# K of both graph attentions spread by one VectorE instruction a chunk; q and v banks swapped; label sums by halves of the chunks

## The chip, the cores and the metric

The kernel runs on one core of a Trainium2 chip. The metric is the device time of one execution in microseconds (us), lower is better. The profile is of one execution; its span runs from the first to the last instruction. The engines are TensorE (PE, with PEld its weight loads), VectorE (DVE), ScalarE (ACT), GpSimd (POOL) and SyncE (SP, which here only issues DMAs).

## What is computed

Four layers act on x of 32 x 32 x 128 (batch, positions, channels): a channel mask, a transformer block, a graph attention layer and a second transformer block with one head. The change lies in the third layer, cut here to its core. It has two graph attentions (d = 0, 1), each of 16 heads of 8 channels, over the first 20 positions as keys:

```
for d in range(2):
    A = adj if d == 0 else adj with its two position axes swapped   # B x 32 x 32 x 11 labels, int
    A = A[:, :, :20, :]
    cond = A.sum(-1)                    # which pairs have an edge
    vb = A @ w_bias + b_bias            # the label bias of a pair
    qh = (x @ Wq[d].T + bq[d]);  kh = (x[:, :20] @ Wk[d].T + bk[d])    # 16 heads of 8
    aff = where(cond > 0, qh . kh / sqrt(8), -9e15) + vb
    out = softmax(aff) @ x[:, :20], then Wout[d], bout[d] by head
output = self_feat + out(d=0) + out(d=1);  x = x + relu(output)
```

## The kernel before

The 1024 rows (32 batch items of 32 positions) are cut into four chunks of 256 rows, c = 0 to 3, each of T = 2 tiles of 128 rows, or CB = 8 batch items. All tensors stay in SBUF; all arithmetic is fp32 but for a few split bf16 constants. Each chunk owns two PSUM tensors, `bank[c][0]` and `bank[c][1]`, of 2 KB a partition, and each has two halves of 256 columns: `a_lo`, `a_hi` (of the first) and `b_lo`, `b_hi` (of the second).

Each engine runs its stages strictly in the order of a written table: `STAGES` gives the order of one chunk's stages on an engine, and `TURNS` a string of digits that says whose turn is next (0 to 3 a chunk, s a shared stage). Nothing is scheduled at run time; an engine waits at a semaphore until its next instruction may start, with all that stands behind it.

The layers go by the index a: a = 0 is the first transformer's attention, a = 1 and 2 are the two graph attentions, a = 3 the last one. For each chunk of a = 0, 1, 2:

- TensorE's stages `qkv` (a, part 0 to 2): q^T into `b_lo`, K^T into `b_hi` (8 items x 32 keys for a = 0, x 20 keys for a = 1, 2), v by two matmuls into `a_lo`. Each part counts up `qkv_mm[c]`.
- `evac_qkv` on ScalarE: q is copied out with scale and bias (L510). K is spread over R = 4 heads of a group by four instructions (L520): copy r holds K where the partition belongs to head r of its group of 32, and zero elsewhere. The mask column `rmask[:, r]` is the instruction's scale and `kbias`, mask times bias, its bias. The result is `kx`, 8 x 4 x kn a partition, which the score matmuls (L1025) stream.
- `evac_values` on VectorE: v is copied out to `vS` (L736), with `v_in[c]` counted up.
- GpSimd's stages v0, v1, v2: v is copied into `vb` in blocks of 32 partitions x 64 elements (L442), 16 copies for a chunk of a = 0 and 1, and 8 of a = 2; the other 8 of a = 2 are DMAs by SyncE. 160 copies in all.
- scores on TensorE into the chunk's two banks, then on VectorE bias (L760), maximum (L768) and subtraction (L772), the exponential on ScalarE (L530), transposes on TensorE (L1038) evacuated by ScalarE (L534), the value matmuls (L1057), and VectorE's L788 and L792.

A graph attention's scores wait for K, q and v of both a = 1 and a = 2 of the chunk, since all of these results pass through the banks that the scores overwrite; the matmuls of a = 2 wait until those of a = 1 are evacuated. Ahead of a chunk's a = 1 stand, on the chunk's way through the engines, the first MLP (TensorE's `up0`, L1067, and `down0`, L1082, ScalarE's gelu, L540), `turn_x1`, `x1t` (a transpose), `rowsum` (two matmuls and VectorE's `zsel`, L877) and `self` (ScalarE's L563 writes the attention's input).

The label sums (stage `edge`) are shared. The label tensor has 352 rows (32 x 11) in `GROUPS` of 128, 128 and 96, turned into fp32 by ScalarE (L501) and multiplied by `wblk` on TensorE (L1101): for each group one matmul for each of the four chunks, chunks 0 and 1 into `edge_sum[0]` = `a_lo[3]`, chunks 2 and 3 into `edge_sum[1]` = `b_lo[3]`. VectorE makes `noedge` (L626) and `edges` (L631) of each half, then one transpose (L637). ScalarE's stage `zero` clears padding (L581, L584, L585) and waits for `edge_mm`, since `pr2` holds the labels till then.

## Time and profile before

| | before |
|---|---|
| device time, median of 3 runs | 151.61 us (151.02 to 152.68) |
| the profiled execution's own time | 151.82 us |
| its span | 150.0 us |
| mean granted TensorE clock | 1.000 |

The profiled execution's time is 1.8 us above its span, and 0.2 us above the median. In the rows further down, an instruction's record is longer than the engine is held by it: two equal neighbours overlap, so the second starts before the first one's record ends.

### The profile page before, as it was taken

To read this page: it belongs to the slowest core of one execution; us is meant where nothing else is said; L and a number is where in the kernel's file an instruction comes from. 1 tells how busy PE (TensorE), PEld (TensorE's weight loads), DVE (VectorE), ACT (ScalarE), POOL (GpSimd) and SP (SyncE) were. 2 spreads that over 40 slices of the span, in tenths; PEclk is the share of its full clock that TensorE was granted. 3 is DMA by queue.
4 is the path that set the end of the run, shared out by engine and by line. 5 is a ranking of instruction groups with operands and counts; after the bars stand their busy time and mean duration, and the time that the engine had idled before them with its cause. 6 is when DMAs were issued, how large, how long until landed. Compare 5 with 4: busy or idle time off the path is not lost.

```text
span 150.0 us, 5700 instructions
## 1 busy us (share of the span) xinstructions
PE 133.3 (89%) x2268; PEld 109.0 (73%) x2268; DVE 112.5 (75%) x400; ACT 105.8 (71%) x226; POOL 67.7 (45%) x228
## 2 busy tenths in 40 slices
PE   7999968788789999999899899896799778989992
PEld 4887856576567888898688786774588566767992
DVE  0588699999699797542483799988799999999331
ACT  2994975799795999999999998443472222894540
POOL 3078874277758701116007888888800512030100
DMA  4999977877740000000200111110000000000004
GB/s 140 295 335 280 398 74 36 44 51 43 40 20 0 4 4 0 2 0 5 17 0 7 13 16 13 17 14 6 4 4 7 0 0 4 0 0 0 4 0 140
DMA packets 14572, 7.64 MB, mean 51 GB/s; under 512 B 9873, under 2 KB 13522, under 8 KB 14546
## 3 DMA queue, kind: packets, MB, share of 16 engines
q1 hardware_dynamic: 13810, 6.99, 27.2%
q8 instruction: 18, 0.29, 0.8%
q10 hardware_dynamic: 736, 0.30, 0.7%
q14 instruction: 8, 0.07, 0.1%
HBM read 5.44 MB, written 0.52 MB: 40 GB/s over the span
## 4 chain that ended last, share of the span: by engine, by line
DVE 29%; ACT 18%; POOL 13%; issue 12%; PE 10%; POOLq 0%; DVEq 0%
POOL vb L442 12%; ACT pr L540 4%; PE bank L1082 4%; ACT kx L520 4%; ACT edgeb L593 3%; DVE pr L772 3%; PE bank L1067 2%; DVE p L843 2%; DVE mx L768 2%; DVE xm L727 2%; DVE st L689 2%; DVE y L792 2%; DVE xn L712 2%; DVE xm L731 2%; DVE rs L788 1%
## 5 line engine op out<-in xcount | busy, mean ns | idle before, releaser
L442 POOL COPY vb<-vS 32x64 f32<-32x64 f32 x160 | 39.8, 249 | 26.9 <-issue 17.3
L415 POOL TENSOR_TENSOR rstd<-var,half 128x2 f32<-128x2 f32 x16 | 11.2, 703 | 37.4 <-DVE var L701 25.4
L520 ACT ACTIVATE kx<-bank,kbias,cst 128x160 f32<-128x160 f32 (+1 forms) x48 | 21.1, 534 | 0.0
L534 ACT ACTIVATE kx<-bank 128x512 f32<-128x512 f32 x24 | 13.6, 597 | 7.0 <-PE bank L1038 6.9
L540 ACT ACTIVATE pr<-bank,col 128x256 f32<-128x256 f32 x32 | 13.8, 480 | 6.1 <-PE bank L1067 6.1
L530 ACT ACTIVATE pr<-pr 128x320 f32<-128x320 f32 (+1 forms) x24 | 12.1, 527 | 7.7 <-DVE pr L772 7.6
L1038 PE MATMUL bank<-cst,pr 128*128 128x128 f32 x96 | 14.3, 281 | 0.6 <-ACT pr L530 0.6
L1025 PE MATMUL bank<-kx,qT 32*32 32x80 f32 (+1 forms) x768 | 12.5, 246 | 2.2 <-issue 1.1
L510 ACT ACTIVATE qT<-bank,bqs 128x256 f32<-128x256 f32 x16 | 7.5, 477 | 8.8 <-PE bank L995 8.8
L1025 PEld LDWEIGHTS bank<-kx,qT 32*32 32x32 f32 x768 | 9.4, 103 | 5.2 <-issue 3.0
L1057 PE MATMUL bank<-vb,kx 128*32 128x36 f32 x768 | 11.1, 201 | 1.4 <-ACT kx L534 0.6
L1038 PEld LDWEIGHTS bank<-cst,pr 128*128 128x128 f32 x96 | 10.4, 141 | 2.4 <-ACT pr L530 1.0
L1057 PEld LDWEIGHTS bank<-vb,kx 128*32 128x32 f32 x768 | 8.8, 111 | 4.4 <-issue 2.9
L916 PE MATMUL bank<-cst,xn 128*128 128x128 f32 x32 | 6.5, 286 | 4.8 <-DVE xn L712 2.0
L760 DVE TENSOR_TENSOR pr<-bank,edgeb 128x320 f32<-128x320 f32 x16 | 7.2, 484 | 3.8 <-PE bank L1025 3.7
L1082 PE MATMUL bank<-w1s,pr 128*128 128x128 f32 x64 | 9.1, 278 | 0.3 <-ACT pr L540 0.3
L923 PE MATMUL bank<-spin 128*128 128x256 f32 x28 | 8.5, 451 | 1.0 <-POOL spin L363 1.0
L916 PEld LDWEIGHTS bank<-cst,xn 128*128 128x128 f32 x32 | 3.8, 141 | 7.1 <-DVE xn L709 2.7
L1067 PE MATMUL bank<-xm,w3s 128*128 128x256 f32 x32 | 8.5, 389 | 0.3 <-DVE xm L731 0.2
L1067 PE MATMUL bank<-xm,w1s 128*128 128x256 f32 x32 | 8.8, 386 | 0.0
L1082 PEld LDWEIGHTS bank<-w1s,pr 128*128 128x128 f32 x64 | 8.2, 191 | 0.8 <-ACT pr L540 0.5
L1082 PE MATMUL bank<-w3s,pr 128*128 128x128 f32 x64 | 8.3, 275 | 0.0
(186 smaller groups left out, 325.3 us busy)
## 6 DMA issues: line engine op xcount, KB each, us to landing
pr<-in_adjT SPq DMA_DIRECT2D x2, 512.0 KB, 6.6
gates<-gaten SPq DMA_DIRECT2D x32, 32.0 KB, 4.1
w1s<-in_w SPq DMA_DIRECT2D x1, 768.0 KB, 10.2
w3s<-in_w SPq DMA_DIRECT2D x1, 640.0 KB, 11.7
vb<-vS SPq DMA_DIRECT2D x32, 8.0 KB, 2.3
out<-xres SPq DMA_DIRECT2D x4, 128.0 KB, 1.9
w2s<-in_w SPq DMA_DIRECT2D x1, 448.0 KB, 12.6
w1s<-in_w SPq DMA_DIRECT2D x1, 384.0 KB, 4.8
```

The costliest lines, as they stand in the source:

```text
L415: pool.tensor_tensor(rstd[c][:, :], var[c][:, :], half[:, :], ALU.pow).then_inc(pool_did[c], 1)
L442: pool.tensor_copy(*value_block(int(name[-1]), c, i, r)).then_inc(vb_pool[c], 1)
L520: last = act.activation(kx[i][c][:, :, r, 0:kn], b_hi[c][:, 0:CB * kn].rearrange("p (b k) -> p b k", k=kn), ACT.Identity, bias=kbias[:, a, ...
L530: act.activation(v, v, ACT.Exp).then_inc(exp_done[c], 1)
L534: act.activation(pT[c][:, i, :], bank[c][i][:, :], ACT.Copy).then_inc(pt_in[c], 1)
L540: act.activation(hid[c][:, i, :], quarter[(i + 2) % 4][c], ACT.Gelu, bias=colof(name, i)).then_inc(gelu_done[c], 1)
L916: last = pe.transpose(dst[:, P * t:P * t + P], src(t), ident)
L1025: last = pe.matmul(bank[c][j // 2][slot:slot + S, R * kn * g:R * kn * (g + 1)], qT[i][c][rows4, S * b:S * b + S], kx[i][c][rows4, b, :, 0: ...
L1038: last = pe.transpose(bank[c][i][:, P * g:P * g + P], w[c][:, i, g, :, :].rearrange("p r k -> p (r k)"), ident)
L1057: last = pe.matmul(bank[c][h][S * b4:S * b4 + S, at:at + VW], pT[c][:, h, P * group + slot:P * group + slot + S], vb[buf(a)][c][:, b4, t, ...
L1067: last = pe.matmul(quarter[(i + 2) % 4][c], w("w1", i), xm[c][:, :], start=True, stop=True)
L1082: last = pe.matmul(b_lo[c][:, P * t:P * t + P], hid[c][:, i, P * t:P * t + P], w("w2", i), start=False, stop=((i, t) == (MLP - 1, T - 1)))
```

## The change

For a = 1 and 2, the q^T matmul writes `a_lo` and the v matmuls write `b_lo`. ScalarE evacuates q as soon as the first of the three parts is done. K is spread by one VectorE instruction, (K + bias) * mask, of 128 x 640, which reads `b_hi` four times over and writes all four copies; it waits for part 3 of `qkv_mm` (v's matmuls), since v shares its bank. Eight such instructions take the place of 32 of ScalarE's. a = 0 keeps its four ScalarE instructions a chunk; `kx` has the copies outermost for all layers now. q of a = 2 waits for q of a = 1, K and v of a = 2 for both K and v of a = 1. The matmuls of the label sums run by halves: all three groups for chunks 0 and 1, then all three for chunks 2 and 3, and VectorE and the turn of chunk 3 wait for their half alone. The tables `STAGES` and `TURNS` have new orders on all engines.

```diff
-                    act.wait_ge(qkv_mm[c], 3 * a + 2)
-                    act.activation(qT[i][c][:, :], b_lo[c], ACT.Identity,
+                    act.wait_ge(qkv_mm[c], 3 * a + (1 if a in (1, 2) else 2))
+                    act.activation(qT[i][c][:, :], a_lo[c] if a in (1, 2) else b_lo[c], ACT.Identity,
...
+            def expand_keys(a, c):
+
+                dve.wait_ge(qkv_mm[c], 3 * a + 3)
+                dve.wait_ge(ld_const, 16)
+                dve.scalar_tensor_tensor(
+                    out=keys(a, c).rearrange("p r b k -> p r (b k)"),
+                    in0=b_hi[c][:, 0:CB * NONGT].unsqueeze(1).to_broadcast([P, R, CB * NONGT]),
+                    scalar=colof("bk2", a - 1), in1=rmask.unsqueeze(2).to_broadcast([P, R, CB * NONGT]),
+                    op0=ALU.add, op1=ALU.mult).then_inc(k_in[c], 1)
...
                         if a == 2:
-                            pe.wait_ge(k_in[c], a)
+                            pe.wait_ge(q_in[c], a)
...
                 elif part == 1:
+                    if a == 2:
+                        pe.wait_ge(k_in[c], a)
+                        pe.wait_ge(v_in[c], a)
...
-                    for cc in CH:
-                        even = S * (1 - cc % 2)
-                        last = pe.matmul(edge_sum[cc // 2], wblk[0:rows, i, even:even + P],
+                    for g, rows in enumerate(GROUPS):
+                        if i == 0:
+                            pe.wait_ge(adj_float, g + 1)
+                        for k in range(2):
+                            cc, even = 2 * i + k, S * (1 - k)
+                            last = pe.matmul(edge_sum[i], wblk[0:rows, g, even:even + P],
```

TensorE, from the mask matmuls (L1091 before, L1111 after) past the label sums (L1101, L1122) to chunk 0's first q, K and v. Before:

```order
L1091 MATMUL bank_1<-cmask,selT 128x128 x6
L1101 MATMUL bank_0<-pr,wblk 128x256 x2
L1101 MATMUL bank_1<-pr,wblk 128x256 x2
L1091 MATMUL bank_1<-cmask,selT 128x128 x2
L916 MATMUL bank_0<-cst,xn 128x128 x2
...
L916 MATMUL bank_0<-cst,xn 128x128 x4
L993 MATMUL bank_1<-xm,w1s 128x256
```

Now:

```order
L1111 MATMUL bank_1<-cmask,selT 128x128 x6
L1122 MATMUL bank_0<-pr,wblk 128x256 x6
L932 MATMUL bank_0<-cst,xn 128x128 x2
L1111 MATMUL bank_1<-cmask,selT 128x128 x2
L1122 MATMUL bank_1<-pr,wblk 128x256 x6
L1011 MATMUL bank_1<-xm,w1s 128x256
L1016 MATMUL bank_1<-xm,w1s 128x256
```

The twelve label matmuls are the same, six and six in place of four and eight; chunk 0's q (L1011) now follows them at once, with the turns of the other chunks (L916, L932) behind it.

ScalarE, from chunk 0's q of a = 1 on (`qT_0`; `pr` from a bank is a gelu, `xm` is `x1t` without and `self` with `col`). Before:

```order
L510 ACTIVATE qT_0<-bank_1,bqs 128x256
L520 ACTIVATE kx_0<-bank_1,kbias,cst 128x8x20 x4
L540 ACTIVATE pr<-bank_0,col 128x256 x2
L593 ACTIVATE edgeb<-edges 32x256 x4
L510 ACTIVATE qT_0<-bank_1,bqs 128x256
L560 ACTIVATE xm<-bank_0 128x256
L540 ACTIVATE pr<-bank_1,col 128x256 x2
L520 ACTIVATE kx_0<-bank_1,kbias,cst 128x8x20 x2
L593 ACTIVATE edgeb<-edges 32x256 x4
L563 ACTIVATE xm<-bank_0,col 128x256
L520 ACTIVATE kx_0<-bank_1,kbias,cst 128x8x20 x2
L510 ACTIVATE qT_1<-bank_1,bqs 128x256
```

Now:

```order
L567 ACTIVATE xm<-bank_0,col 128x256 x2
L514 ACTIVATE qT_0<-bank_0,bqs 128x256
L597 ACTIVATE edgeb<-edges 32x256 x4
L544 ACTIVATE pr<-bank_1,col 128x256 x2
L514 ACTIVATE qT_1<-bank_0,bqs 128x256
L544 ACTIVATE pr<-bank_0,col 128x256
L544 ACTIVATE pr<-bank_1,col 128x256
L544 ACTIVATE pr<-bank_0,col 128x256
L514 ACTIVATE qT_0<-bank_0,bqs 128x256
L544 ACTIVATE pr<-bank_1,col 128x256
L514 ACTIVATE qT_1<-bank_0,bqs 128x256
```

The K copies are gone, two of the four `edgeb` groups moved back, and chunk 1's `self` stands right behind chunk 0's.

VectorE, from chunk 0's v of a = 1 on (`vS_0`). Before:

```order
L736 COPY vS_0<-bank_0 128x256 x2
L877 SCALAR_TENSOR_TENSOR zsel<-bank_1,selTb 96x256
L803 TENSOR_TENSOR xm<-bank_1,gates 128x256
L809 TENSOR_TENSOR xres<-xm,xres 128x256
L760 TENSOR_TENSOR pr<-bank_0,edgeb 128x16x20
L760 TENSOR_TENSOR pr<-bank_1,edgeb 128x16x20
L768 TENSOR_REDUCE mx<-pr 128x16 x2
...
L877 SCALAR_TENSOR_TENSOR zsel<-bank_1,selTb 96x256
L809 TENSOR_TENSOR xres<-xm,xres 128x256
L736 COPY vS_1<-bank_0 128x256
```

Now:

```order
L747 SCALAR_TENSOR_TENSOR kx_0<-bank_1,col,cst 128x640
L740 COPY vS_0<-bank_1 128x256
L747 SCALAR_TENSOR_TENSOR kx_0<-bank_1,col,cst 128x640
L747 SCALAR_TENSOR_TENSOR kx_1<-bank_1,col,cst 128x640
L740 COPY vS_1<-bank_1 128x256
L740 COPY vS_0<-bank_1 128x256
L747 SCALAR_TENSOR_TENSOR kx_1<-bank_1,col,cst 128x640
L817 TENSOR_TENSOR xm<-bank_1,gates 128x256
L823 TENSOR_TENSOR xres<-xm,xres 128x256
L774 TENSOR_TENSOR pr<-bank_0,edgeb 128x16x20
```

Four of the eight new instructions (L747) stand here, and chunk 1's v comes ahead of chunk 0's softmax (L774) instead of behind most of it. The other four stand for chunks 2 and 3 further on, between chunk 1's softmax and chunk 1's values.

## Rows read from the trace of the kernel before

**Rows 1.** The page: busy time and share; the chain that ended last, by engine, by line.

```profile
PE 133.3 (89%) x2268; PEld 109.0 (73%) x2268; DVE 112.5 (75%) x400; ACT 105.8 (71%) x226; POOL 67.7 (45%) x228
...
DVE 29%; ACT 18%; POOL 13%; issue 12%; PE 10%; POOLq 0%; DVEq 0%
POOL vb L442 12%; ACT pr L540 4%; PE bank L1082 4%; ACT kx L520 4%; ACT edgeb L593 3%; DVE pr L772 3%; PE bank L1067 2%; DVE p L843 2%; DVE mx L768 2%; DVE xm L727 2%; DVE st L689 2%; DVE y L792 2%; DVE xn L712 2%; DVE xm L731 2%; DVE rs L788 1%
```

**Rows 2.** Busy us (count) in five stretches, after its length: PE, PEld, DVE, ACT, POOL.

```profile
20.00:50.00 30.00, 25.40 (x552) 20.09 (x553) 27.52 (x81) 23.45 (x46) 18.87 (x69) 1.00 0.60 35
50.00:65.00 15.00, 14.73 (x159) 12.75 (x158) 9.87 (x38) 14.84 (x35) 3.15 (x7) 1.00 0.01 2
65.00:80.00 15.00, 14.40 (x155) 12.52 (x154) 7.56 (x20) 14.51 (x36) 4.11 (x18) 1.00 0.07 5
80.00:110.00 30.00, 26.42 (x867) 20.89 (x867) 24.71 (x75) 20.28 (x49) 23.74 (x85) 1.00 0.13 11
110.00:137.00 27.00, 24.09 (x378) 19.40 (x377) 25.85 (x122) 13.54 (x28) 5.01 (x7) 1.00 0.01 2
```

**Rows 3.** Groups of instructions by form: busy us, mean ns of one, idle before.

```profile
L520 ACT ACTIVATE kx<-bank,kbias,cst 128x160 f32<-128x160 f32 x32 | 13.4, 511 | 0.0
...
L760 DVE TENSOR_TENSOR pr<-bank,edgeb 128x320 f32<-128x320 f32 x16 | 7.2, 484 | 3.8 <-PE bank L1025 3.7
...
L772 DVE TENSOR_TENSOR pr<-bank,mx 128x512 f32<-128x512 f32 x8 | 5.3, 681 | 0.0
```

**Rows 4.** Timeline of ScalarE: start, length, instructions.

```profile
63.74 1.63 ACT L520 ACTIVATE kx<-bank,kbias,cst 128x160 f32<-128x160 f32 x4
...
71.80 0.47 ACT L563 ACTIVATE xm<-bank,col 128x256 f32<-128x256 f32 x1
```

**Rows 5.** Timeline of GpSimd; in brackets idle before, and who ended it.

```profile
66.99 3.41 POOL L442 COPY vb<-vS 32x64 f32<-32x64 f32 x12 [4.74 <-issue]
78.36 2.25 POOL L442 COPY vb<-vS 32x64 f32<-32x64 f32 x8 [7.96 <-issue]
...
101.96 5.22 POOL L442 COPY vb<-vS 32x64 f32<-32x64 f32 x16
```

**Rows 6.** Timeline of VectorE.

```profile
66.45 0.42 DVE L736 COPY vS<-bank 128x256 f32<-128x256 f32 x1
...
74.25 0.89 DVE L760 TENSOR_TENSOR pr<-bank,edgeb 128x320 f32<-128x320 f32 x2 [1.60 <-PE bank L1025]
...
77.82 0.41 DVE L736 COPY vS<-bank 128x256 f32<-128x256 f32 x1
79.79 0.42 DVE L877 SCALAR_TENSOR_TENSOR zsel<-bank,selTb 96x256 bf16<-96x256 f32 x1 [1.55 <-PE bank L1138]
...
81.93 0.49 DVE L760 TENSOR_TENSOR pr<-bank,edgeb 128x320 f32<-128x320 f32 x1 [1.39 <-PE bank L1025]
...
101.94 0.53 DVE L712 TENSOR_SCALAR xn<-xres,rstd 128x128 f32<-128x128 f32 x2 [0.99 <-POOL rstd L415]
```

**Rows 7.** Timeline of TensorE around chunk 0's q, K and v of a = 1.

```profile
59.49 1.50 PE L1082 MATMUL bank<-w1s,pr 128*128 128x128 f32 x12
60.83 1.03 PE L1067 MATMUL bank<-xm,w1s 128*128 128x256 f32 x4
61.70 0.59 PE L993 MATMUL bank<-xm,w2s 128*128 128x256 f32 x2
62.13 0.43 PE L995 MATMUL bank<-xm,w2s 128*128 128x160 f32 x2
```

**Rows 8.** Timeline around the label sums, all engines.

```profile
20.66 3.62 PE L1101 MATMUL bank<-pr,wblk 128*128 128x256 f32 x16
...
24.32 0.52 ACT L584 ACTIVATE pr<-pr 128x384 uint32<-128x384 uint32 x1 [2.55 <-PE bank L1101]
...
25.36 0.60 PE L993 MATMUL bank<-xm,w1s 128*128 128x256 f32 x2
...
26.72 0.46 ACT L510 ACTIVATE qT<-bank,bqs 128x256 f32<-128x256 f32 x1
```

More of the change, by code:

```diff
@@ L207, in build @@
         ones96 = sb("ones96", [P, PARTS * B])
[L208 removed]
+        kbias = sb("kbias", [P, R])
         half = sb("half", [P, T])
@@ L236, in build @@
         mx = per_chunk("mx", [P, PAIRS, G * R])
-        pT = [kx[0][c][:, :, :, :].rearrange("p (i g) r k -> p i (g r k)", i=PAIRS) for c in range(NC)]
+        pT = [kx[0][c][:, :].rearrange("p (i w) -> p i w", i=PAIRS) for c in range(NC)]
         rs = per_chunk("rs", [P, 2, T * 2 * R])
@@ L623, in edge_bias @@
                 if part in (0, 2):
-                    dve.wait_ge(edge_mm, 1)
+                    dve.wait_ge(edge_mm, half + 1)
                     at[half]["noedge"] = step(
@@ L992, in qkv @@
                         pe.wait_ge(xm_done[c], 3)
-                    pe.matmul(b_lo[c], w("wq", at), src[:, :], start=True, stop=True).then_inc(qkv_mm[c], 1)
+                    pe.matmul(a_lo[c] if a in (1, 2) else b_lo[c], w("wq", at), src[:, :], start=True, stop=True).then_inc(qkv_mm[c], 1)
                 elif part == 1:
+                    if a == 2:
+                        pe.wait_ge(k_in[c], a)
+                        pe.wait_ge(v_in[c], a)
                     pe.matmul(b_hi[c][:, 0:CB * kn], w("wk", at),
@@ L998, in qkv @@
                 else:
-                    if a == 2:
-                        pe.wait_ge(v_in[c], a)
+                    dst = b_lo[c] if a in (1, 2) else a_lo[c]
                     wv = wvp[:, :] if a == 3 else w("wv", at)
                     for t in range(T):
-                        last = pe.matmul(a_lo[c][:, P * t:P * t + P], src[:, P * t:P * t + P], wv,
+                        last = pe.matmul(dst[:, P * t:P * t + P], src[:, P * t:P * t + P], wv,
                                          start=True, stop=True)
@@ L1094, in stage @@
                 elif name == "edge":
[L1095 removed]
                     if i == 0:
                         pe.wait_ge(ld_wblk, 16)
[L1098 to L1106 removed]
+                    for g, rows in enumerate(GROUPS):
[4 more added lines that the diff above has]
+                            last = pe.matmul(edge_sum[i], wblk[0:rows, g, even:even + P],
+                                             adjf[g][0:rows, CW * cc:CW * cc + CW],
+                                             start=(g == 0 and k == 0), stop=(g == len(GROUPS) - 1 and k == 1))
+                    last.then_inc(edge_mm, 1)
                 elif name in ("turn_x0", "turn_x1", "turn_x2", "turn_x3"):
```

58 lines of the change are left out of this document (28 added, 30 removed).

## The prediction

> **What bounds the kernel now.** I read the page's busy shares and its chain first, then the busy time by stretches, then the timelines of the engines where the chain changes hands. The shares [rows 1] show TensorE at 89%, VectorE at 75% and ScalarE at 71%, none of them a plain bound; the chain names VectorE, ScalarE and GpSimd in turn. The stretches [rows 2] tell who limits where:
>
> - 20 to 50 us: VectorE 27.52 of 30 us busy.
> - 50 to 80 us: ScalarE 29.35 and TensorE 29.13 of 30 (two rows added), VectorE only 17.43. This is the first MLP mixed with the start of the graph attentions. ScalarE has no room, and neither has TensorE, by these records.
> - 80 to 110 us: VectorE 24.71, GpSimd 23.74. GpSimd's copies of v run in one piece here: it starts chunk 1's at 78.36, after 7.96 us of idleness, and its last 16 at 101.96 [rows 5]. They are 12% of the chain [rows 1].
> - 110 to 137 us: VectorE 25.85 of 27. It is the bound.
>
> Why GpSimd starts late: chunk 1's v leaves PSUM at 77.82 [rows 6], 11.4 us after chunk 0's at 66.45 [rows 6], because chunk 1's `self` is evacuated only at 71.80 [rows 4], behind K copies, gelus and label copies on ScalarE, and because on VectorE v then stands behind chunk 0's softmax.
>
> **The change part by part.**
>
> *ScalarE's K copies go.* 32 instructions, 13.4 us busy [rows 3]; four neighbours take 1.63 us with a record of 0.51 [rows 3, 4], so 0.37 apart, 32 x 0.37 = 11.9 us at the least. I take 12 us off ScalarE, all of it between 63 and 91 us. It is not 12 us off the end: in 50 to 80 TensorE is as full as ScalarE, with 0.87 us idle.
>
> *VectorE's new instruction.* 128 x 640 with its tensor in PSUM; no row has it. The nearest are L772 (512 elements, PSUM source, 681 ns) and L760 (320, PSUM, 484 ns) [rows 3]: (681 - 484) / 192 = 1.03 ns an element, so a record of 681 + 128 x 1.03 = 813 ns. Eight L772 keep the engine busy for 5.3 us, 0.66 each, so the new one would for 0.66 + 0.13 = 0.79, less where a neighbour of its own kind or v's copy overlaps its end (the 0.66 counts some L772 whole). Bounds: 0.66 (it is no shorter than 512 elements) and 0.81 (nothing overlaps): 5.3 to 6.5 us for eight. I take 0.75, a little under the 0.79 since v's copy mostly stands right behind: **6.0 us more on VectorE**. A gain from it is excluded, since nothing leaves VectorE.
>
> A sum by the two PSUM forms' line above leaves 484 - 320 x 1.03 = 154 ns fixed in a VectorE record [rows 3]. The Trainium skill ("Perfetto Trace Analysis", section Optimizing Scalar/DVE Operations) speaks against such a move: it gives an access overhead of about 125 ns for VectorE on PSUM and 51 ns for ScalarE. With its 0.96 GHz for VectorE ("VectorE: DVE Perf Modes", Specifications) and one element a cycle, an estimate by the pages is 0.79 us an instruction, 6.3 us for eight, in place of my 6.0.
>
> *Where these 6.0 us lie.* Four of the eight stand where VectorE has room: from 50 to 80 it is idle 12.6 us [rows 2]. The other four (chunks 2 and 3) fall near 80 us, where 5.3 us are idle up to 110 [rows 2].
>
> *Label sums by halves.* 24 matmul records in all, before and after. 16 take 3.62 us from 20.66 on [rows 8], 0.226 each, and end at 24.3. Now 12 run ahead of chunk 0's turn and 12 behind it, 2.7 us from about 21.0 (chunk 1's two mask matmuls, which ran ahead of the turn, go between): end 23.7. Chunk 0's q follows at once instead of at 25.36 [rows 8], 1.6 us earlier, and ScalarE's q and K of that chunk at about 25.1 in place of 26.72 [rows 8]. ScalarE's 2.55 us wait for the sums (L584) shrinks by 0.6. From there VectorE limits; it has 2.5 us idle in 20 to 50 [rows 2], which caps what can be kept. I keep **1.2 us** at 50 (bounds 0 and 1.6).
>
> *The new order around a = 1.* TensorE now has eight more pieces ahead of chunk 0's q: two ups (two of them 0.87 from the next row, so 0.43 each), two rowsum matmuls of the same size, one down (0.45: three in 1.34), two turns (half a down, 0.22 each) and one self (a bf16 matmul, put at 0.11): 4 x 0.43 + 0.45 + 2 x 0.22 + 0.11 = 2.7 us [rows 7]. Its start moves from 61.70 [rows 7] to 61.7 + 2.7 - 1.2 = 63.2. One up (0.43), q 0.43, K 0.27, v 0.44: v's matmuls end at 64.8. VectorE's K takes 0.75, v leaves at 65.7 to 66.1, against 66.45 now: GpSimd starts no later. Next comes the one new wait I see: VectorE's K of a = 2 stands behind v of a = 1 and waits for TensorE's K and v of a = 2, which in turn wait until both are evacuated: 0.35 + 0.43 + 0.44 after that, so VectorE idles about 1.3 us, and 1.0 us again for chunk 1, with chunk 1's K and v queued behind the first. Even so chunk 1's v is out at about 69.4, against 77.82: **GpSimd's 8 us hole closes**, and its copies are no limit after 80. I count this by the waits it ends: VectorE's 0.99 at 101.94 on GpSimd's `rstd` [rows 6].
>
> *VectorE from there.* Chunk 0's softmax starts near 72.3 (now 74.25), chunk 1's, whose scores VectorE now awaits 1.39 us at 81.93, near 76.3 [rows 6]. TensorE reaches chunk 3's `rowsum` near 78.8, and VectorE's `zsel` is done at 79.2, against 80.2 [rows 6]: 1.0 us ahead, with the four K instructions, chunk 1's first softmax (six instructions, 2.4 us) and its v of a = 2 (0.3) done in addition. Against before, what is left for VectorE is 2.4 and 0.3 less, and 3.0 more for the other four K: +0.3. So 0.7 us are won if its idle time after 80 stays, and what its idle time shrinks by comes on top. Of the 5.3 us in 80 to 110, 1.39 at 81.93, about 1.1 of waits for v's matmuls of chunks 2 and 3 (both engines reach them in better order) and 0.99 at 101.94 can go, 3.5 us; the waits inside the new order take some back. I take 1.9 of 3.5.
>
> The sum: 0.7 + 1.9 = 2.6 us, the 1.2 us of the first part being in the 0.7. Span 150.0 - 2.6 = 147.4; the profiled execution's 151.82 becomes 149.2; it stands 0.2 above the median, so I predict **149.0 us**. A cross-check by VectorE: its work grows by 6.0, so its idle time must fall by 8.6. Of 15.1 us idle from 20 to 80 [rows 2] it must lose 6.7, and 1.9 of the 5.3 behind that.
>
> **The rivals.**
>
> *No change (151.4).* ScalarE was not the limit. For it: TensorE is 29.13 of 30 us busy in 50 to 80 and does the same work, and VectorE is the bound from 110 on. Against: the idle time at 81.93 and 101.94 is not TensorE's lack of time but order. If none of the 3.5 us is won and half of the first part's 1.2 is lost, 0.7 - 0.6 = 0.1 is won, 0.4 if a third of it is: 151.2 to 151.5.
>
> *Slower: VectorE's four late K instructions.* Near 80 VectorE turns into the bound; if chunk 2's and 3's K (3.0 us) stand before softmax and values of chunks 0 and 1 that ScalarE and TensorE wait for, each holds those up by 0.75, and their idle time is passed on to VectorE's own end. All 3.0 us on the path and none of the 3.5 won, the first part lost: 151.6 + 3.0 - 0.4 = 154.2. It decides from the point where VectorE's idle time in 80 to 110 stays above about 5 us. Against: that stretch has such idle time, and K of a chunk is itself what ScalarE delivered there.
>
> *More (146.8).* All 3.5 us go, and more of the 2.5 us idle in 20 to 50 is used, 0.6 above the 1.2: 151.6 - 0.7 - 3.5 - 0.6 = 146.8. For it: each piece is there as idle time; against: all of it has to go at once.
>
> **How the numbers follow.** Forecast 0.50 (own range 147.8 to 150.2), no change 0.26, slower 0.11, more 0.13. About 1% (1.5 us) is what a measurement of this kernel can tell from no change. Faster by over 1% (under 150.1): nearly all of the forecast and the larger gain, 0.61. Slower by over 1% (over 153.1): 0.10. Within 1%: 0.29. The range leaves out the far part of the largest gain and most of the slower case: 146.8 to 152.4.
>
> **What would show it.** Right: ScalarE's busy time near 94 us, VectorE's near 118.5, the new instruction's record at 0.8 us; chunk 1's v out before 71 us, with GpSimd's hole in front of it under 3 us; chunk 0's first q at about 23.7; VectorE's idle time in 50 to 80 under 8 us and in 80 to 110 near 3. Wrong: the new instruction above 0.9 us; TensorE waiting for VectorE's K or v at a = 2 for more than a microsecond a chunk; VectorE's idle time behind 80 us as large as before, with the waits merely renamed.

## The result and the profile after

| | before | after |
|---|---|---|
| device time, median of 22 runs each, one chip | 152.38 us | 151.18 us |
| ratio to before, 95% interval | | 0.9948 (0.9925 to 0.9971) |
| the profiled execution's own time | 151.82 us | 150.03 us |
| its span | 150.0 us | 148.2 us |

The change makes the kernel 0.5% faster, about 0.8 us by the ratio, where 2.6 us were forecast. Two more comparisons of the same kernel gave 0.9932 and 0.9935. The ratio leaves out executions that took over 1.5% more than the fastest of their kernel, five of before's 22 and one of after's, so it lies nearer to 1 than the quotient of the medians, 0.992. The profiled execution of after is the shortest of its 22, so the profiled pair (1.8 us apart) shows more than the medians do.

The page of after: busy shares and the chain that ended last, by engine and by line, against [rows 1].

```profile
PE 133.6 (90%) x2268; PEld 107.9 (73%) x2268; DVE 118.6 (80%) x408; ACT 94.6 (64%) x194; POOL 69.0 (47%) x226
...
PE 32%; DVE 19%; POOL 13%; ACT 11%; issue 8%; POOLq 0%; DVEq 0%
POOL vb L446 12%; PE bank L1087 7%; PE bank L1102 6%; PE bank L1077 3%; PE bank L1058 3%; ACT kx L524 2%; ACT pr L534 2%; DVE xm L731 2%; DVE xm L735 2%; PE bank L1045 2%; PE bank L932 2%; PE bank L1011 2%; DVE st L693 2%; DVE p L857 2%; ACT kx L538 1%
```

ScalarE lost 11.2 us and VectorE gained 6.1, as worked out. The chain passed from VectorE and ScalarE to TensorE, but GpSimd's v copies hold the same 12% of it as before. Busy time by stretches of after, with the columns and stretches of [rows 2]:

```profile
20.00:50.00 30.00, 26.66 (x600) 20.47 (x603) 28.70 (x87) 26.84 (x51) 19.53 (x73) 1.00 0.57 35
50.00:65.00 15.00, 14.87 (x129) 13.04 (x130) 10.63 (x36) 9.48 (x24) 2.07 (x3) 1.00 0.01 2
65.00:80.00 15.00, 14.10 (x213) 11.72 (x211) 11.51 (x25) 10.37 (x24) 9.12 (x33) 1.00 0.10 8
80.00:110.00 30.00, 26.51 (x885) 21.39 (x885) 27.07 (x79) 16.74 (x38) 21.07 (x69) 1.00 0.11 10
```

VectorE's idle time from 50 to 80 is 7.9 us (12.6 before), from 80 to 110 it is 2.9 (5.3 before). All that is as forecast. The new instruction in the groups by shape, with two others that read PSUM (L786, L740) and two that take a scalar from memory (L635) or not (L893):

```profile
L747 DVE SCALAR_TENSOR_TENSOR kx<-bank,col,cst 128x640 f32<-128x640 f32 x8 | 7.0, 881 | 4.5 <-PE bank L1023 4.5
L786 DVE TENSOR_TENSOR pr<-bank,mx 128x512 f32<-128x512 f32 x8 | 5.3, 680 | 0.0
L740 DVE COPY vS<-bank 128x256 f32<-128x256 f32 x12 | 4.9, 413 | 0.0
L893 DVE SCALAR_TENSOR_TENSOR zsel<-bank,selTb 96x256 bf16<-96x256 f32 x4 | 1.7, 418 | 3.2 <-PE bank L1157 3.2
L635 DVE SCALAR_TENSOR_TENSOR edges<-bank,col,noedge 64x256 f32<-64x256 f32 x2 | 0.9, 473 | 0.0
```

VectorE's timeline of after from chunk 0's K of a = 1 on (start, record, instruction, idle time before it and what ended it):

```profile
65.19 0.88 DVE L747 SCALAR_TENSOR_TENSOR kx<-bank,col,cst 128x640 f32<-128x640 f32 x1 [2.14 <-PE bank L1023]
65.99 0.42 DVE L740 COPY vS<-bank 128x256 f32<-128x256 f32 x1
67.98 1.68 DVE L747 SCALAR_TENSOR_TENSOR kx<-bank,col,cst 128x640 f32<-128x640 f32 x2 [1.57 <-PE bank L1023]
69.57 0.74 DVE L740 COPY vS<-bank 128x256 f32<-128x256 f32 x2
71.12 0.88 DVE L747 SCALAR_TENSOR_TENSOR kx<-bank,col,cst 128x640 f32<-128x640 f32 x1 [0.81 <-PE bank L1023]
...
81.32 0.42 DVE L893 SCALAR_TENSOR_TENSOR zsel<-bank,selTb 96x256 bf16<-96x256 f32 x1 [2.05 <-PE bank L1157]
```

The waits behind K are those of the forecast (1.57 and 0.81 for 1.3 and 1.0) and chunk 1's v is copied out from 69.57 on, not from 77.82 (the two copies there, of chunk 1's first v and chunk 0's second, end at 70.31). The last row is the surprise: chunk 3's `zsel`, at 79.79 before [rows 6], now starts at 81.32 after 2.05 us of idleness. TensorE and GpSimd of after tell why:

```profile
78.50 0.60 PE L1058 MATMUL bank<-cst,pr 128*128 128x128 f32 x4
80.21 0.47 PE L1077 MATMUL bank<-vb,kx 128*32 128x36 f32 x32 [1.11 <-POOL vb L446]
80.61 0.67 PE L1157 MATMUL bank<-xm,ones 128*96 128x256 f32 x2
...
66.53 1.09 POOL L446 COPY vb<-vS 32x64 f32<-32x64 f32 x4 [8.03 <-issue]
70.11 7.72 POOL L446 COPY vb<-vS 32x64 f32<-32x64 f32 x24 [2.48 <-issue]
77.89 0.29 POOL L424 COPY vb<-band 128x128 f32<-128x128 f32 x1
78.24 4.03 POOL L446 COPY vb<-vS 32x64 f32<-32x64 f32 x12
```

GpSimd's table now takes the v stages of chunks 0 and 1 in turn. It copies one stage of chunk 0 (four copies at 66.53), then stands 2.48 us until chunk 1's v is there although twelve copies of chunk 0 could be done, and the last of chunk 0's are made behind chunk 1's, near 80. TensorE's value matmuls of chunk 0 (L1077) wait for them, and chunk 3's `rowsum` (L1157), on which VectorE's `zsel` hangs, stands behind them in TensorE's queue. The same `rowsum` in before, 1.45 us earlier:

```profile
79.16 0.59 PE L1138 MATMUL bank<-xm,ones 128*96 128x256 f32 x2
```

The wait at 80.21 is one of two. The waits of TensorE on GpSimd's copies from 80 to 110 us (us in total, times, longest), and GpSimd's copies ahead of the second:

```profile
PE bank L1077 <- POOL vb L446: 2.3, 2, 1.2
...
90.42 9.15 POOL L446 COPY vb<-vS 32x64 f32<-32x64 f32 x28
```

The second, 1.23 us, ends with the value matmuls at 98.67, while GpSimd makes 28 copies without a pause. It stands in both repeats of after too, and the trace of before has neither wait.

### The profile page after: what moved, and what is told of

Same layout as the page of the kernel before. It is cut to its first block, busy times and chain, and to the rows that moved or that the text cites. A ratio compares the mean times of both kernels' runs of the same rounds, so it can differ in the third digit from the quotient of the medians.

```text
span 148.2 us, 5686 instructions
## 1 busy us (share of the span) xinstructions
PE 133.6 (90%) x2268; PEld 107.9 (73%) x2268; DVE 118.6 (80%) x408; ACT 94.6 (64%) x194; POOL 69.0 (47%) x226
## 4 chain that ended last, share of the span: by engine, by line
PE 32%; DVE 19%; POOL 13%; ACT 11%; issue 8%; POOLq 0%; DVEq 0%
POOL vb L446 12%; PE bank L1087 7%; PE bank L1102 6%; PE bank L1077 3%; PE bank L1058 3%; ACT kx L524 2%; ACT pr L534 2%; DVE xm L731 2%; DVE xm L735 2%; PE bank L1045 2%; PE bank L932 2%; PE bank L1011 2%; DVE st L693 2%; DVE p L857 2%; ACT kx L538 1%
## 5 line engine op out<-in xcount | busy, mean ns | idle before, releaser
L446 POOL COPY vb<-vS 32x64 f32<-32x64 f32 x160 | 41.5, 259 | 25.7 <-issue 16.5
L1045 PE MATMUL bank<-kx,qT 32*32 32x80 f32 (+1 forms) x768 | 13.1, 247 | 1.3 <-issue 0.8
L1077 PE MATMUL bank<-vb,kx 128*32 128x36 f32 x768 | 11.2, 201 | 3.1 <-POOL vb L446 2.3
L1077 PEld LDWEIGHTS bank<-vb,kx 128*32 128x32 f32 x768 | 8.7, 111 | 7.2 <-issue 6.1
L747 DVE SCALAR_TENSOR_TENSOR kx<-bank,col,cst 128x640 f32<-128x640 f32 x8 | 7.0, 881 | 4.5 <-PE bank L1023 4.5
L1087 PE MATMUL bank<-xm,w1s 128*128 128x256 f32 x32 | 9.4, 389 | 0.0
L1102 PE MATMUL bank<-w1s,pr 128*128 128x128 f32 x64 | 8.4, 278 | 0.1
L1102 PEld LDWEIGHTS bank<-w3s,pr 128*128 128x128 f32 x64 | 7.9, 192 | 0.4
L932 PE MATMUL bank<-cst,xn 128*128 128x128 f32 x32 | 6.4, 287 | 1.9 <-DVE xn L713 0.9
L524 ACT ACTIVATE kx<-bank,kbias,cst 128x256 f32<-128x256 f32 x16 | 8.0, 576 | 0.0
```

The source lines that it names most:

```text
L446: pool.tensor_copy(*value_block(int(name[-1]), c, i, r)).then_inc(vb_pool[c], 1)
L524: last = act.activation(keys(a, c)[:, r, :, :], b_hi[c][:, 0:CB * kn].rearrange("p (b k) -> p b k", k=kn), ACT.Identity, bias=kbias[:, r:r ...
L932: last = pe.transpose(dst[:, P * t:P * t + P], src(t), ident)
L1045: last = pe.matmul(bank[c][j // 2][slot:slot + S, R * kn * g:R * kn * (g + 1)], qT[i][c][rows4, S * b:S * b + S], keys(a, c)[rows4, :, b, ...
L1077: last = pe.matmul(bank[c][h][S * b4:S * b4 + S, at:at + VW], pT[c][:, h, P * group + slot:P * group + slot + S], vb[buf(a)][c][:, b4, t, ...
L1087: last = pe.matmul(quarter[(i + 2) % 4][c], w("w1", i), xm[c][:, :], start=True, stop=True)
```

## The experiments

For each profiled execution two stretches between fixed marks say more than its time: A, from the end of the channel mask on VectorE to the start of the first GELU on ScalarE, and B, from there to the end of the span. M is the sum of the records of the mask's last three large instructions on VectorE (L680, L682, L685 in after).

| kernel | M | A | B | ratio to before, 95% interval |
|---|---|---|---|---|
| before | 1.05 | 36.38 | 98.97 | 1 |
| after | 1.20 | 35.35 | 98.02 | 0.9948 (0.9925, 0.9971) |
| after_again | 1.71 | 36.19 | 98.03 | 0.9932 (0.9897, 0.9967) |
| after_third | 1.71 | 35.86 | 97.95 | 0.9935 (0.9901, 0.9968) |
| e_halves | 1.30 | 36.16 | 98.86 | 1.0002 (0.9965, 1.0038) |
| e_pool | 1.83 | 35.29 | 97.55 | 0.9853 (0.9789, 0.9917) |
| e_nobias | 2.04 | 35.20 | 97.97 | 0.9876 (0.9822, 0.993) |
| e_kbias3 | 1.12 | 37.40 | 98.30 | 0.9937 (0.9898, 0.9975) |
| e_quiet | 1.01 | 36.93 | 98.51 | 1.0005 (0.9963, 1.0048) |
| e_b_quiet | 1.02 | 37.24 | 99.06 | 1.0084 (1.0049, 1.0119) |
| e_kact | 1.18 | 35.51 | 105.88 | 1.0441 (1.038, 1.0502) |
| e_nohalves | 1.70 | 40.33 | 98.06 | 1.0283 (1.0216, 1.0349) |
| e_sums_whole | 1.86 | 38.45 | 98.30 | 1.0136 (1.0059, 1.0213) |
| e_spin | 1.71 | 35.25 | 98.25 | 0.9967 (0.9924, 1.001) |
| e_ttwait | 1.13 | 35.69 | 98.27 | 0.9922 (0.9885, 0.9959) |
| e_vfirst | 1.71 | 35.29 | 96.64 | 0.9837 (0.9777, 0.9897) |
| e_spin_all | 1.70 | 36.78 | 97.31 | 0.9879 (0.9814, 0.9945) |
| e_best | 1.15 | 37.04 | 97.21 | 0.9852 (0.9793, 0.9911) |

B of kernels that are alike behind the first GELU (after three times, and the six that differ ahead of it: three kbias, quiet, nohalves, sums_whole, spin, ttwait) lies between 97.95 and 98.51, so a single B is good to a few tenths. For A and M of before there is one profile.

**The changed kernel again.**

> The changed kernel once more, beside the variants, so that these can be compared with it on one chip. Ratio to before 0.995; the span of a profiled execution 148 to 150 us. It shows whether TensorE's wait for GpSimd's copies of chunk 0's v (1.1 us at 80.2) is there again.

Median 151.32 us. B is 98.03, as in the first profile; M is 0.5 longer, and A 0.84: TensorE had waited 1.46 us for the late mask, its mean granted clock fell to 0.85 from 16 to 19 us and 0.59 from 19 to 22, and the twelve label matmuls behind the wait took 4.54 us in place of 2.86, a good part of them at the lower of its two levels (1.2 GHz). TensorE's wait for GpSimd's copies is there again, 1.11 us. What differs between these two executions of one kernel lies ahead of the first GELU.

**GpSimd takes chunk 0's v first.** In GpSimd's turns the nine places 0 1 0 1 1 0 1 s 0 become 0 0 0 0 s 1 1 1 1 (s is the last chunk's flags):

```diff
-    "pool": "sss02s3s10 0s10011212 s223033s31 230101101s 0003330223 3221031312 221203123",
+    "pool": "sss02s3s10 0s10011212 s223033s31 230000s111 1003330223 3221031312 221203123",
```

> The changed kernel with GpSimd's order alone mended: the four copy stages of chunk 0's v of a = 1 and the last flags ahead of those of chunk 1, instead of alternating. Theory W (the change turned ScalarE's delay into a new wait of TensorE for GpSimd's copies, in front of chunk 3's rowsum): the 1.1 us wait at 80.2 goes, chunk 0's copies end near 72 instead of 80, chunk 3's zsel on VectorE comes 1 to 1.5 us earlier, and the time falls by 0.7 to 1.5 us against the changed kernel. Rival T (TensorE is full in 50 to 80, VectorE from there on, so waits here are noise): the wait goes, the time stays within 0.3 us.

```profile
67.70 4.58 POOL L446 COPY vb<-vS 32x64 f32<-32x64 f32 x16 [8.04 <-issue]
72.34 0.29 POOL L424 COPY vb<-band 128x128 f32<-128x128 f32 x1
72.70 8.45 POOL L446 COPY vb<-vS 32x64 f32<-32x64 f32 x24
...
79.70 0.60 PE L1058 MATMUL bank<-cst,pr 128*128 128x128 f32 x4
80.23 0.47 PE L1077 MATMUL bank<-vb,kx 128*32 128x36 f32 x32
80.62 0.67 PE L1157 MATMUL bank<-xm,ones 128*96 128x256 f32 x2
```

TensorE does not wait at L1077 here any more; the second wait, 1.23 us at 98.69, stays. The execution started 1.17 us later (first GELU at 51.36 for 50.19), yet `rowsum` stands where it was (80.62); counted from the first GELU, chunk 3's `zsel` is 1.2 us earlier. B falls to 97.55, below every one of the other nine. Of 1.1 us at the wait 0.4 to 0.5 reach the end, less than theory W's 0.7 and more than rival T's 0.3. The medians on that chip are 0.74 us apart (151.32 and 150.58). The ratio's interval lies below that of after and overlaps those of its two repeats.

**K without its bias.** The bias adds one constant to all logits of a query and drops out of the softmax.

```diff
-                dve.scalar_tensor_tensor(
+                dve.tensor_tensor(
...
-                    scalar=colof("bk2", a - 1), in1=rmask.unsqueeze(2).to_broadcast([P, R, CB * NONGT]),
-                    op0=ALU.add, op1=ALU.mult).then_inc(k_in[c], 1)
+                    in1=rmask.unsqueeze(2).to_broadcast([P, R, CB * NONGT]), op=ALU.mult).then_inc(k_in[c], 1)
```

> The changed kernel with K of a = 1 and 2 spread without its bias, by a tensor_tensor of K and mask: the same 128 x 640 elements, no scalar operand. (The bias adds the same number to all logits of a row and head, which the softmax takes out again, so the result stands.) Theory S (the record of 881 ns is 813 by the line through the two tensor_tensor rows plus about 60 for the scalar read from SBUF): record 0.81 to 0.83 us, and 0.5 us less VectorE work. If VectorE's work is what eats the gain (rival V), the time falls by 0.4 to 0.5 us; if it is the wait on GpSimd (theory W), by 0.2 or less.

```profile
L747 DVE TENSOR_TENSOR kx<-bank,cst 128x640 f32<-128x640 f32 x8 | 6.5, 822 | 4.5 <-PE bank L1022 4.5
```

822 ns for 881: the price in the forecast, 813, was that of an instruction without a scalar operand from memory. The other 60 ns are, I argue, that operand's: L635 against L893 above, which differ in it (and in the type that they write), are 55 apart. The edit also drops one of the two operations, so this run alone does not separate the two. But 0.5 us less on VectorE made B 97.97, no different from after. By this profile VectorE's K is not what the end hangs on; it waits 4.5 us for TensorE ahead of its K instructions in both. The timed runs do not settle it: the median of six is 0.63 us below that of after_again on the same chip, more than rival V's 0.4 to 0.5. One of the six had a granted clock below 0.995, and seven of the twelve of after_again; of those at full clock the medians are 150.89 and 151.14. So up to 0.3 us may be VectorE's work.

**Before with the label sums by halves alone.**

```diff
-SHARED = {"pe": [("edge", 0), ("edge", 1), ("edge", 2)],
+SHARED = {"pe": _parts("edge", 2),
```

> The kernel before with the label sums by halves alone, all else as before (one shared stage of TensorE fewer, its order else the same). The prediction kept 1.2 us for it at 50 us. In the order of before, chunk 0's q still stands behind the turns of chunks 2 and 1, so the label sums end 0.5 us earlier at most: gelu's table load on ScalarE 0 to 0.5 us earlier, and the time 0 to 0.4 us less than before. A gain near 1.2 us would say that the halves are worth it by themselves; none, that what the changed kernel is ahead at 50 us comes from the new order.

ScalarE's copy of chunk 0's q starts 11.22 us behind the mask in place of 12.03, chunk 0's first exponential 20.79 in place of 21.31, the first GELU 36.16 in place of 36.38. The 0.8 us are used up on the way, and the median does not move.

**The changed kernel without the halves**, twice: with VectorE's order as it is, and with its first reading of the sums (L630) moved behind chunk 0's xm.

```diff
-SHARED = {"pe": _parts("edge", 2),
+SHARED = {"pe": [("edge", 0), ("edge", 1), ("edge", 2)],
...
-                    dve.wait_ge(edge_mm, half + 1)
+                    dve.wait_ge(edge_mm, 1)
```

> The changed kernel with the label sums as they were: three groups of eight matmuls, the second and third group ahead of chunk 0's q, one semaphore at the end of all; orders of the other engines, K step and banks as changed. The matmuls are the same 24; only what chunk 0's q is queued behind differs. Theory E (the halves are worth the 1.2 us that was forecast): chunk 0's q, and all behind it, 1.2 us later up to the first exponentials, first GELU 35.35 + 1.2 = 36.5 us behind the channel mask, from there to the end 98.0 us, median 0.8 to 1.3 us above the changed kernel's, ratio to before near 1.000 to 1.003. Rival F (as in before with halves alone, where the median did not move: other work of the start, VectorE's norms above all, takes the gain): median within 0.4 us of the changed kernel's, ratio 0.993 to 0.997.

> The changed kernel with the label sums in three groups again (the second and third ahead of chunk 0's q), and VectorE's first reading of them (L630), which waited 3.8 us in the first try, set behind chunk 0's xm. Theory E (1.2 us for the halves): from the end of the channel mask to the first GELU 36.3 to 36.8 us (35.2 to 35.35 changed at full clock), median 0.8 to 1.4 us above the changed kernel's 151.2 to 151.4. Rival F (the start takes the gain elsewhere, as in before with halves alone): 35.2 to 35.9 us, median within 0.4 us of the changed kernel's.

Both missed by far: A 40.33 and 38.45, where 36.8 was the most that was expected. In the first VectorE stands 3.80 us at L630 with chunk 0's xm behind it, so its 5 us price the order and not the sums; TensorE's granted clock also fell in it, to 0.61 from 19 to 22 us and 0.50 from 31 to 34. In the second, TensorE's timeline, then the busy time in two stretches of 3 us (the granted clock is the third number from the end), then the timeline of after:

```profile
17.05 1.99 PE L1121 MATMUL bank<-pr,wblk 128*128 128x256 f32 x8
20.83 0.44 PE L932 MATMUL bank<-cst,xn 128*128 128x128 f32 x2 [1.78 <-DVE xn L713]
21.20 0.71 PE L1111 MATMUL bank<-cmask,selT 32*128 32x128 f32 x4
21.84 5.41 PE L1121 MATMUL bank<-pr,wblk 128*128 128x256 f32 x16
```

```profile
22.00:25.00 3.00, 3.00 (x10) 2.45 (x11) 1.69 (x8) 0.00 (x0) 1.42 (x3) 0.64 0.68 33
25.00:28.00 3.00, 3.00 (x12) 2.27 (x10) 0.62 (x2) 0.72 (x2) 0.00 (x0) 0.79 0.86 43
```

```profile
16.50 2.86 PE L1122 MATMUL bank<-pr,wblk 128*128 128x256 f32 x12
20.27 0.44 PE L932 MATMUL bank<-cst,xn 128*128 128x128 f32 x2 [0.91 <-DVE xn L713]
20.65 0.71 PE L1111 MATMUL bank<-cmask,selT 32*128 32x128 f32 x4
21.28 2.86 PE L1122 MATMUL bank<-pr,wblk 128*128 128x256 f32 x12
```

With 8 matmuls ahead of the turn in place of 12, TensorE waits 1.78 us for VectorE's first normed tokens, not 0.91, and the mean granted clock behind it falls to 0.64, which makes a good part of the stretch 1.2 GHz and not 2.4. Sixteen matmuls take 5.41 us, where 3.62 were read in before at full clock [rows 8]. Of the 3.1 us that A is longer than in after, 1.8 are the clock and 0.9 the four matmuls. All six timed runs had a granted clock under 0.995 too, and the ratio stands 2% above the changed kernel's, 3 us. So by this pair the halves are worth about 3 us in the changed order, over half of it through the clock, and in the old order nothing: this part of the change has no price of its own apart from the order that it stands in.

**K back on ScalarE in the changed order**, four instructions behind each q, banks as before.

```diff
-            ("x1t", 0), ("self", 0), ("qkv1", 0), ("qkv2", 0), *_parts("exp1", PAIRS), *_parts("turn1", PAIRS),
+            ("x1t", 0), ("self", 0), *_parts("qkv1", 3), *_parts("qkv2", 3), *_parts("exp1", PAIRS), *_parts("turn1", PAIRS),
...
-            ("rowsum", 0), ("k1", 0), ("v1", 0), ("k2", 0), ("v2", 0), *_parts("soft1", PAIRS + 2), *_parts("values1", 2),
+            ("rowsum", 0), ("v1", 0), ("v2", 0), *_parts("soft1", PAIRS + 2), *_parts("values1", 2),
```

> The changed kernel's orders and label sums, but K of both graph attentions spread by four ScalarE instructions a chunk behind q, banks as before the change (q below K, v in the other bank), the eight VectorE instructions gone; GpSimd makes all three kbias again, so this run is to be set against the one that has only these put back, and the two differ by the K step alone. Theory C (the K step is what the change earns after the first GELU: 16 ScalarE instructions of 511 and 484 ns, 7.9 us, come back between q and K's users, and TensorE waits for ScalarE behind them as it did at 62 us before): from first GELU to the end 98.6 to 99.2 us, median 0.6 to 1.1 us above the run with three kbias. Rival D (the gain comes from the orders and from q no longer waiting for K's matmul; who spreads K matters little since VectorE loses what ScalarE wins): from first GELU to the end 97.8 to 98.2 us, and both medians within 0.3 us.

Worse than both theories: B 105.88, 7.6 us above the run with three kbias. Waits from 52 to 112 us (us in total, times, longest):

```profile
DVE vS L741 <- PE bank L1023: 9.7, 6, 3.1
...
PE bank L1012 <- ACT kx L525: 3.5, 3, 1.7
...
PE bank L1045 <- ACT kx L525: 2.9, 1, 2.9
```

TensorE now waits for ScalarE's K, and VectorE for v behind TensorE. Not all of the 7.6 us is order: behind such waits TensorE's granted clock fell to 0.81 from 95 to 100 us and 0.66 from 100 to 105, where two q matmuls take 1.22 us and not 0.60. The new order lives on K being elsewhere than on ScalarE; only the whole (order and K together, B from 98.97 to 98.02) has a price of its own.

**GpSimd beside the channel mask.** The change also drops two small GpSimd instructions (two of three kbias, 0.55 us). All that GpSimd does behind them comes earlier, beside VectorE's last mask instructions. In after_third, VectorE then GpSimd:

```profile
14.30 0.34 DVE L680 SCALAR_TENSOR_TENSOR selsc<-logk,top,score 32x128 f32<-32x128 f32 x1
...
14.68 0.47 DVE L682 SCALAR_TENSOR_TENSOR sel<-logk,top,keepc 32x128 f32<-32x128 f32 x1
...
15.26 0.90 DVE L685 TENSOR_SCALAR cmask<-sel,sums 32x128 f32<-32x128 f32 x1
...
15.09 0.99 POOL L411 TENSOR_TENSOR pr<-brow,pr 1x384 f32<-1x384 f32 x1
```

L685, 0.33 to 0.39 us where L411 is not beside it, ends 0.08 us behind GpSimd's L411. M is 1.7 to 2.0 in nine of the ten profiles of kernels with one kbias and no added wait of GpSimd, and 1.05 to 1.30 in the four with three (before, e_halves, e_kbias3, e_kact). The exception is the first profile of after, where the mask ended at 14.84 and L411 began at 14.84. In e_pool it is L682 that begins behind L411 and takes 1.03 us. So the first profile hides a delay that the others have. The Trainium skill ("SBUF — State Buffer", section Who interferes with whom) has VectorE share a pair of ports with GpSimd. A VectorE instruction in a mode that uses both ports and a GpSimd instruction exclude each other: who issues first has the pair for the whole instruction and the other is blocked; `tensor_scalar` is among those that can enter such a mode. The end of L685 0.08 us behind L411 agrees.

Four runs on what it costs: e_kbias3 has the two kbias instructions again; e_quiet (after) and e_b_quiet (before) wait for the mask ahead of all bias copies (in e_quiet GpSimd's last bias copy also goes behind its first two inverse roots, where before has it), e_ttwait ahead of the first subtraction, L411, alone:

```diff
+                    if k == 0:
+                        pool.wait_ge(mask_done, 1)
                     chain(pool.tensor_tensor(brest[:, 1, :], left, brest[:, 0, :], ALU.subtract))
```

> The changed kernel with the two GpSimd instructions put back that the change drops (kbias for both graph attentions, which nothing reads for them now). They ran at 10.2 to 10.8 us before the change, and without them GpSimd's bias work begins 0.55 us earlier, beside VectorE's last three instructions of the channel mask. Theory A (GpSimd's earlier work and VectorE's mask instructions get in each other's way; the late mask leaves TensorE idle, and its clock falls in more of the executions): the two instructions on the selected scores, L680 and L682, take 0.34 us each again and the mask's last, L685, 0.37 us; the granted clock is below 0.995 in no more of the timed executions than before the change (6 of 23) rather than in 10 of 22; the median lies 0.4 to 0.8 us below the changed kernel's. Theory B (the mask's instructions vary from execution to execution whatever GpSimd does, and the changed kernel's profile was merely a good one): the three take up to 0.5 to 1.0 us here too, and the ratio to before stays at 0.993 to 0.995.

> The changed kernel in which GpSimd, having cleared the bias rows, waits until VectorE has finished the channel mask before it copies and splits them; their last copy goes behind the first two inverse roots, as before the change. Theory A of the run with two more kbias instructions: the mask's three instructions take 0.34, 0.34 and 0.37 us in every execution, the first inverse root starts within 0.3 us of where it does now, and the median is 0.5 to 0.9 us below the changed kernel's (151.2), ratio to before 0.987 to 0.991. Theory B: ratio 0.992 to 0.996. A rival of its own: the bias work, now ending near 19 us, holds up the inverse roots by 0.3 to 0.6 us and the ratio is 0.995 to 1.0.

> The kernel before with the same wait of GpSimd on the channel mask ahead of its bias copies. In its profile the bias copy (14.11 to 14.60 us) lies beside the mask's last instruction (14.31 to 14.68 us), which took 0.37 us. Theory A: before is nearly clear of this already, so the wait brings 0 to 0.3 us, ratio 0.998 to 1.001. Theory B: the same, 1.0. If instead before gains as much as the changed kernel does by the wait (0.5 us or more), the mask costs both alike and is no reason for the lost part of the gain.

All three brought the mask's instructions back to 0.33 to 0.45 us, and none the time: theory A is right that GpSimd's earlier work stretches the mask, and wrong on the sum. GpSimd's bias copies, moved back, now hold up its inverse roots; TensorE's wait for the first normed tokens is 1.78 us in e_kbias3, and its granted clock 0.50 from 22 to 25 us. The clock was below 0.995 in 5 of the 12 timed runs of e_kbias3 and 9 of the 12 of e_quiet, against 5 of 29 of before on that chip. The seven of e_kbias3 at full clock have a median of 150.57, the other five 152.12. Before lost 0.8% by the wait, so GpSimd is nearly as tight there.

> The changed kernel once more, to be set beside the next run on the same chip. The mask's three instructions L680, L682, L685 take 1.7 us together by both theories of the next run's expectation if its profile is like most (1.20 in the first profile of this kernel, 1.71 in the second); ratio to before 0.991 to 0.996.

> The changed kernel in which GpSimd waits for the end of VectorE's channel mask ahead of the first subtraction of the bias split only (L411, a TENSOR_TENSOR that started at 14.84 us in the changed kernel's profile, while the mask ended there at 14.84; the two casts ahead of it stay beside the mask). Theory K (VectorE's last mask instruction, L685, shares its time with that subtraction and is stretched from 0.37 to 0.90 us in most executions): L685 takes 0.40 us or less, the three together 1.0 to 1.3 us, the mask ends 0.5 us earlier behind the first of them, the roots start no later, and the median is 0.3 to 0.6 us below that of the changed kernel on the same chip. Theory L (the stretch is not from that subtraction, or TensorE and the loads hide it): L685 0.90 us still, or medians within 0.2 us of each other.

```profile
14.92 0.33 DVE L687 TENSOR_SCALAR cmask<-sel,sums 32x128 f32<-32x128 f32 x1
...
15.40 0.99 POOL L413 TENSOR_TENSOR pr<-brow,pr 1x384 f32<-1x384 f32 x1 [0.73 <-DVE cmask L687]
```

The cause is shown: the wait in front of that one instruction brings L685 (L687 here) from 0.90 to 0.33. Its price is not: the medians on one chip are 151.38 and 151.10, 0.28 apart, between the two theories, and the intervals overlap. Of the runs at full clock the medians are 151.50 (seven) and 150.67 (six), of the others 151.25 (five) and 151.70 (six): too few to say what the mask costs.

**Idle matmuls for the clock.**

```diff
                     last.then_inc(edge_mm, 1)
+                    if i == 0:
+                        keep_clock(b_lo[3], 3)
```

> The changed kernel with three idle matmuls of 128x256 (0.24 us each at full clock by the row at 13.80 us) behind the first half of the label sums, where TensorE waits 0.9 to 1.8 us for VectorE's first normed tokens (0.91 us in the changed kernel's profile, 1.78 in that of the run with two more kbias instructions, whose second half of the sums took 4.27 us for 2.86 since the clock had fallen to half). Theory G (the executions in which that wait is longer lose 1 to 1.5 us to the clock, and this is why the medians gained less than the profiled pair): hardly any timed execution below a clock of 0.995, highest times 1 us lower, median 0.2 to 0.5 us below the changed kernel's. Rival H (what spreads the times is the arrival of the loads, and the clock is only its sign): share of executions with a low clock falls but the median stays within 0.2 us, or rises by up to 0.3 us since the idle matmuls hold up the transpose in the executions with the short wait.

Theory G's remedy fails. 4 of 12 timed runs still had a granted clock below 0.995 (7 and 5 of 12 in the two repeats of after, on other chips), and the median, 151.69, was no lower. The four took 152.63 to 153.19 us, the eight others 151.40 in the median, so a low clock went with 1.2 us more or above. The gap that I filled was not the one of after_again, which lies ahead of the mask matmuls; e_spin_all, with the same idle matmuls, waited 1.43 us there and fell to 0.58.

**Towards a better kernel.**

> The changed kernel with three edits that each take work out of the way of GpSimd's v copies: VectorE copies v out of its bank ahead of spreading K of the same chunk; GpSimd takes chunk 0's four v stages of a=1 before chunk 1's; K is spread by one TENSOR_TENSOR without its bias (the bias adds the same to each logit of a query and drops out of the softmax). Theory I (TensorE's two waits on these copies, 2.3 us in the changed kernel, are what is left to win): both waits gone or under 0.3 us, from first GELU to the end 97.0 to 97.4 us (98.02 changed, 97.55 with GpSimd's order alone), ratio to before 0.977 to 0.984. Rival J (VectorE's logits now come 0.75 us later for K of each chunk, which is what TensorE then waits for): 97.5 to 98.0 us, no better than GpSimd's order alone, ratio 0.985 to 0.989.

> The last two together: v ahead of K, GpSimd's order, K without its bias, and three idle matmuls behind the first half of the label sums. Theories G and I together: ratio to before 0.974 to 0.981, 0.2 to 0.5 us below the run without the idle matmuls. H and J together: within 0.2 us of that run, 0.985 to 0.99.

> The run with v ahead of K, GpSimd's order and K without its bias, with the same wait ahead of the first bias subtraction. By theory K 0.3 to 0.6 us below that run's ratio of 0.984: 0.979 to 0.982; by theory L 0.982 to 0.986. From first GELU to the end 96.6 us as there by both.

e_vfirst also moves chunk 1's K of a = 2 behind chunk 0's maximum, as its place in the turns goes with v's. Both of TensorE's waits on GpSimd's copies are gone, and B is 96.64, 1.4 us under after and below the 97.0 that theory I had as its lowest. The median is 149.81 us against 152.77 of before on that chip: **ratio 0.984, the best kernel here**, 1% under the changed one. Its interval overlaps that of e_pool; B, 0.9 us lower, sets them apart. GpSimd's order alone and K without its bias alone each leave the second wait (1.23 us at 98.69 and at 99.42), so v ahead of K, or the three together, ended it; no run has v ahead of K alone. The idle matmuls (e_spin_all) and the wait at the mask (e_best) add nothing to it. Their B of 97.31 and 97.21 may mean that a late start also shifts what meets what further on; no run shows it.

## Why the prediction was wrong

2.6 us were forecast and, by the three ratios, 0.8 to 1.0 measured. Two steps failed. Behind the first GELU 0.95 us were won where 1.4 were forecast, since GpSimd's copies came in the wrong order for TensorE; and of the 1.2 us ahead of it next to nothing is left.

- **What bounds the kernel**: right. ScalarE had no room and VectorE had; ScalarE's busy time 94.6 (94 forecast), VectorE's 118.6 (118.5).
- **VectorE's K instruction**: mis-sized within its bounds' reach. 6.0 us were taken, 5.3 to 6.5 allowed. By record it is 881 ns, above the 813 that I had as the upper bound; two in a row are 0.80 apart (1.68 for two records of 0.88), so eight hold the engine for 6.4 us. The Trainium skill's figures ("Perfetto Trace Analysis", section Optimizing Scalar/DVE Operations) had come to 6.3. In e_nobias 0.5 us less of it left B where it was.
- **The new order up to the softmax**: right. Chunk 0's q of a = 1 at 63.41 (63.2 forecast), chunk 1's v out by 70.3 (69.4), chunk 0's and 1's softmax at 72.72 and 76.81 (72.3, 76.3).
- **"TensorE reaches chunk 3's `rowsum` near 78.8, and VectorE's `zsel` is done at 79.2"**: this step failed. `rowsum` began at 80.61 and `zsel` ended at 81.74. I had taken GpSimd out of the sum once its hole was closed ("its copies are no limit after 80") and never followed which chunk it copies first: TensorE waits for them 1.11 us at 80.21 and 1.23 at 98.67. e_pool shows the price: it gives back 0.47 us, as much as B fell short (forecast 2.6 - 1.2 = 1.4, measured 0.95). The rest of the 1.8 us lateness at `rowsum` is my count of what TensorE has to do ahead of it (in e_pool, with no wait, it is still 0.65 late when counted from the first GELU). The step's two numbers do not fit each other either, if 78.8 is the start of `rowsum`: in before `zsel` ended 1.05 us behind that start (79.16, 80.21). From 78.8 that makes 79.85, 0.4 us ahead of before and not 1.0, so the term of 0.7 us was 0.6 too high.
- **VectorE's idle time**: right in size, 7.9 and 2.9 us for "under 8" and "near 3". That a stretch has the forecast idle time did not mean that the end came as early as forecast.
- **"I keep 1.2 us at 50"**: right in the profiled pair, where A fell by 1.03, but this step failed in a usual execution. Since the kernels differ by 0.8 to 1.0 us by the ratios and B by 0.95, next to nothing is left of the start's gain. The records show one place: the mask's last instructions take 0.65 us longer (M 1.7 and not 1.05), by a part of the change that I had costed at nothing and not even named, two GpSimd instructions fewer. What of that reaches the end is open: e_kbias3, e_quiet and e_ttwait took it away, and the medians did not clearly follow. The lower clock is more frequent in the changed kernel (below 0.995 in 22 of its 46 timed runs, in 28 of the 103 of before for which it is on record), but in the runs above that the gain is no larger: 151.14 against 152.06 on one chip, 151.50 against 152.10 on the other. So the cause of this part stays open.
- **The rivals**: "no change" (151.2 to 151.5 us) was to hold if none of the 3.5 us was won and half of the start's gain lost. The start lost that half and more; of the idle time in 80 to 110, 2.4 us went, so the first condition did not hold.

## What to carry to other kernels

When a change speeds up the supply of an engine that works through a written order (here GpSimd's copies), follow that engine's queue item by item: alternating between two chunks makes it wait for the later one with work of the earlier at hand, and makes the earlier one late for its reader. An instruction that is dropped moves everything behind it on its engine; look what it comes to stand beside, and look in several executions: GpSimd's L411 started with L685's end in one profile, and 0.17 us ahead of its start in others. Parts of a change that were ordered together could not be priced here by undoing one: three such runs (e_sums_whole, e_nohalves, e_kact) came out 3 to 8 us above the changed kernel, a falling clock included, and the whole change is worth 1.
